# A rewritten opening: step 0's tables copied within SBUF, weight checks split, three table passes on GpSimd

### Which function is being tuned?

```python
# 1: S4-like kernel generation
dA = (1.0 + dtA / 2) / (1.0 - dtA / 2)
V = jnp.exp(jnp.log(dA)[:, :, None] * jnp.arange(L))        # powers of dA
h = 2.0 * jnp.einsum('chn,hnl->chl', C * B[None], V).real
# 2: RWKV block ("attn")
k, v, r = jnp.split(_layernorm(x, g1, b1) @ W_tm, 3, axis=-1)   # each mixed with the previous token
y, _ = _wkv(time_decay, time_first, k, v)                       # recurrence over tokens
x = x + sigmoid(r) * y
kk = _layernorm(x, g2, b2) @ W_cm                               # mixed with the previous token
x = x + rr * (jnp.square(jax.nn.relu(kk)) @ W_cp)
h = _layernorm(h + x)
# 3: feed-forward
f = silu(tlin(h, w1)) * tlin(h, w2)
f = gelu(tlin(f, h1)); f = gelu(tlin(f, h2))
h = _layernorm(h + tlin(f, w3))
```

### What was edited?

- Step 0's rows of the table (and the first token's) are copied from the table tile in SBUF straight to where they are used; the store to DRAM still happens, but step 0 doesn't read it back.
- Sixteen weight pieces are checked ahead of the first token, and six between the parts of steps 0 and 1. The order of the pieces changes: w3 before h2. Tables now lie in the space of late h2 pieces and of `hb`.
- VectorE makes passes 0 and 1. GpSimd makes passes 2, 3 and 4 with its own scratch tile, between its parts of steps 0 and 1.
- Steps 0 and 1 are written out by hand on each engine. VectorE's parts of B of chunk 0 and A of chunk 1 alternate, with the four relus ahead of the recurrence's sum.
- The first token's sigmoid becomes a tanh; some loads move from the sync queue to ScalarE's.

```diff
+        def first_table(eng, t):
+            row = tg_first[t * NS:(t + 1) * NS, 1]
+            eng.dma_start(pq[0:NS, t], row[:, :, 0:USE]).then_inc(ld_a, 16)
...
             def load_0():
-                eng.wait_ge(put_t[0], 32)
-                rows = tpq[CH - 1][NS:, (QC - 1) * REC:]
+                rows = tg_first[NS:, 0, QC - 1]
...
@@ gpsimd
                 if t == 0:
                     after(eng, a_pe, "tok1", n - 1)
-                    if isinstance(n, int) and n == 0:
-                        after(eng, o_pe, "tok", 0)
+                    if first:
+                        after(eng, o_vec, "z", 0)
                 else:
                     after(eng, g_pool, "zs0", n)
+                    if first:
+                        after(eng, o_pe, "tok", 0)
...
+            def opening():
+                eng.wait_ge(modes, 1)
+                pass_part(2, 0)
+                wait_a(0)
+                g_modes(0, 0)
+                g_modes(0, 1)
+                pass_part(2, 1)
+                pass_part(2, 2)
+                a_sum(0, 0)
+                a_sum_sq(0, 0)
+                pass_part(2, 3)
+                pass_part(2, 4)
+                a_d2(0, 0)
+                wait_a(1)
+                g_modes(1, 0)
+                g_modes(1, 1)
+                pass_part(3, 0)
+                pass_part(3, 1)
+                b_sum(0, 0)
+                a_sum(1, 1)
+                b_sum_sq(0, 0)
+                a_sum_sq(1, 1)
+                pass_part(3, 2)
+                pass_part(3, 3)
+                pass_part(3, 4)
+                wait_a(2)
+                g_modes(2, 0)
+                g_modes(2, 1)
+                a_d2(1, 1)
+                b_xx(0, 0)
+                pass_part(4, 0)
+                pass_part(4, 1)
+                pass_part(4, 2)
+                b_sum3(0, 0)
+                b_sum_sq3(0, 0)
+                pass_part(4, 3)
+                pass_part(4, 4)
@@ scalar
-            for i in range(NPIECE):
-                piece(i)
-            any_low(NPIECE - 1)
+            def opening():
+                for i in range(13):
+                    piece(i)
+                eng.wait_ge(tab, 1)
+                first_table(eng, 1)
+                for i in range(13, 16):
+                    piece(i)
+                o_x()
+                piece(16)
+                a_x(0, 0)
+                o_sq()
+                piece(17)
+                a_sq(0, 0)
+                tables(LN_EXP)
+                o_rstd()
+                a_rstd(0, 0)
+                a_prev(0, 0)
+                piece(18)
+                piece(19)
...
+                a_tanh_y(0, 0)
+                piece(20)
+                a_x(1, 1)
+                b_prev(0, 0)
+                b_sq(0, 0)
+                piece(21)
...
             def c_silu(n, m):
                 after(eng, c_pe, f"w{m}", n)
+                if isinstance(n, int) and n == 0 and m == 0:
+                    eng.wait_ge(tab_pool, 3)
@@ vector
+            def opening():
+                pass_part(1, 0)
+                pass_part(1, 1)
+                pass_part(1, 2)
+                o_v()
+                g_v(0, 0)
+                g_v(0, 1)
+                pass_part(1, 3)
+                pass_part(1, 4)
+                o_sum()
+                o_center()
...
+                b_norm(0, 0)
+                a_norm(1, 1)
+                b_relu(0, 0)
+                for j in range(3):
+                    a_mix(1, j)
+                b_relu(0, 1)
+                wkv_max(1, 1)
+                b_relu(0, 2)
+                b_relu(0, 3)
+                gather_flag()
+                wkv_sum(1, 1)
+                g_v(2, 0)
+                wkv_bb(1, 1)
+                b_res(0, 0)
+                set_flag()
+                wkv_new(1, 1)
+                wkv_aa(1, 1)
+                wkv_gap(1, 1)
+                b_center3(0, 0)
+                g_v(2, 1)
+                b_out(0, 0)
+                wkv_out(1, 1)
@@ tensor
-            for i in range(NPIECE):
-                difference(i)
-            o_tok()
+            def opening():
+                for i in range(16):
+                    difference(i)
+                o_tok()
+                a_tok(0, 0)
+                a_tok(0, 1)
+                difference(16)
+                o_mean()
+                a_mean(0, 0)
+                difference(17)
+                o_var()
+                a_var(0, 0)
+                o_kvr()
...
+                difference(18)
+                difference(19)
+                a_tok(1, 0)
+                a_tok(1, 1)
+                difference(20)
+                b_mean(0, 0)
+                a_mean(1, 1)
+                difference(21)
...
```

More of the change, by code:

```diff
@@ L262, in build @@
         lo_used = sem("lo_used")
-        put_t = [sem("put_first"), sem("put_t0"), sem("put_t1")]
+        put_t = [sem(f"put_t{i}") for i in range(len(PASSES))]
         tab = sem("tab")
+        tab_pool = sem("tab_pool")
+        modes = sem("modes")
+        ef_free = sem("ef_free")
+        su_pass = sem("su_pass")
+        ld_prm = sem("ld_prm")
         put_o = [sem("put_o0"), sem("put_o1")]
@@ L348, in build @@
                            wlo[LO_W3 + 4 * j:LO_W3 + 4 * j + 4].rearrange("m p x -> p m x"), C))
+        for c in range(FT):
+            pieces.append((h2[:, c], W_h2[:, c], wlo[LO_H2 + c:LO_W3:FT].rearrange("m p x -> p m x"), C))
         assert len(pieces) == NPIECE
@@ L373, in _, with load_c @@
         def _(eng):
-            def rotated(tile, dram):
-                eng.dma_start(tile[:, 0:QC], dram[:, QP - QC:]).then_inc(ld_w, 16)
-                eng.dma_start(tile[:, QC:], dram[:, 0:QP - QC]).then_inc(ld_w, 16)
             for t in range(2):
[L380 to L384, removed]
+                rotated(eng, EX[t * NS:(t + 1) * NS, 0], log_dt[t:t + 1, :].broadcast_to([NS, QP]))
+            rotated(eng, EX[:, 1], a_re)
             for h in range(2):
                 eng.dma_start(cin0[h * NS:(h + 1) * NS].rearrange("p r b -> p (r b)"), c_in[CH - 1, NS:, (QC - 1) * 2 * NB:]).then_inc(ld_0, 16)
+            def load_c(n):
+                x = chunk(c_in, n).rearrange("(t n) x -> n t x", t=2)
+                for h in range(2):
+                    eng.dma_start(cin[h * NS:(h + 1) * NS].rearrange("p t q r b -> p t (q r b)"), x).then_inc(ld_a, 16)
+            load_c(0)
             eng.dma_start(W_tm[:], w_tm).then_inc(ld_tm, 16)
@@ L420, in load_a @@
                     i = max(j for j in range(len(PASSES)) if sum(PASSES[:j]) <= n + 1)
[L421 to L424, removed]
+                    eng.wait_ge(put_t[i], 16 if i else 32)
+                load_c(n)
                 for t in range(2):
@@ L477, in stages @@
                     load_a(n + 1)
-                if has("B", n) and not (isinstance(n, int) and n == 1):
+                if has("B", n):
                     load_m(n - 1, 0)
@@ L516, in _ @@
             load_q(0, 1)
-            stages(0, 0)
+            eng.wait_ge(tab, 2)
             put_pass(1)
+            load_a(1)
+            eng.wait_ge(tab_pool, 1)
             put_pass(2)
-            stages(1, 1)
+            load_a(2)
+            load_m(0, 2)
+            load_m(0, 3)
+            load_q(0, 2)
+            load_q(0, 3)
+            eng.wait_ge(tab_pool, 2)
             put_pass(3)
+            eng.wait_ge(tab_pool, 3)
             put_pass(4)
@@ L524, in _ @@
             with eng.If(eng.value_load(flag_i[0:1, 0:1], min_val=0, max_val=1)):
-                for i in range(1, 3):
-                    eng.wait_ge(put_t[i], 32)
+                for i in range(3, 5):
+                    eng.wait_ge(put_t[i], 16)
                 straight(stages_low, 2)
@@ L629, in d_sum_sq, with going, did, double @@
                 eng.tensor_tensor(hs4[:], sq4[:, 0], sq4[:, 1], ALU.add).then_inc(*d_pool.step("sum_sq"))
-            wait_a(0)
-            g_modes(0, 0)
-            g_modes(0, 1)
+            k = 0
+            def going(ins):
+                nonlocal k
+                k += 1
+                ins.then_inc(su_pass, 1)
+            def did(ins):
+                going(ins)
+                eng.wait_ge(su_pass, k)
+            def double(i, at, gap, n, j):
+                m, q0, t = table(i)
+                re, im = t[:, :, at:at + n], t[:, :, at + gap:at + gap + n]
+                re2, im2 = t[:, :, at + n:at + 2 * n], t[:, :, at + gap + n:at + gap + 2 * n]
+                zr = Z[:, 0, q0:q0 + m, j:j + 1].broadcast_to([P, m, n])
+                zi = Z[:, 1, q0:q0 + m, j:j + 1].broadcast_to([P, m, n])
+                w0, w1 = (zp[:, r, 0:m * n].rearrange("p (q n) -> p q n", n=n) for r in range(2))
+                going(eng.tensor_tensor(re2, re, zr, ALU.mult))
+                going(eng.tensor_tensor(w0, im, zi, ALU.mult))
+                going(eng.tensor_tensor(im2, re, zi, ALU.mult))
+                did(eng.tensor_tensor(w1, im, zr, ALU.mult))
```

(158 more changed lines are left out.)

107 lines of the change are left out of this document (43 added, 64 removed).

### What does the profiler show before the change?

One profiled execution on the slowest core, in us unless ns is written; L12 is line 12 of the kernel. 1 busy time (PEld: TensorE's weight loads), 2 busy tenths in 40 slices (PEclk: granted clock), 3 DMA queues, 4 the chain that ended last, 5 costly groups with the idle time before them and its releaser, 6 DMA issues.

```text
span 2385.7 us, 41488 instructions
## 1 busy us (share of the span) xinstructions
PE 2266.1 (95%) x15268; PEld 2083.4 (87%) x15268; DVE 1734.3 (73%) x3259; ACT 1457.3 (61%) x2705; POOL 1078.2 (45%) x1298
## 2 busy tenths in 40 slices
PE   8457999999999999999999999999999999999997
PEld 3337999999999999999999999999999999999887
DVE  5777777777777777777777777777777777777641
ACT  7334666666665666566656666666666666656644
POOL 1213445444554444445445444554444445544433
PEclk9667999999999999999999999999999999999998
DMA  7112111111111111111111111111111011111100
GB/s 241 31 41 72 35 44 49 49 29 43 41 41 43 48 49 41 31 49 40 40 45 49 49 31 41 49 38 42 45 49 48 26 46 40 40 45 41 41 23 10
DMA packets 145119, 110.39 MB, mean 46 GB/s; under 512 B 59920, under 2 KB 137872, under 8 KB 144912
## 3 DMA queue, kind: packets, MB, share of 16 engines
q1 hardware_dynamic: 141744, 96.13, 13.9%
q10 hardware_dynamic: 3168, 11.54, 1.5%
HBM read 95.05 MB, written 12.58 MB: 45 GB/s over the span
## 4 chain that ended last, share of the span: by engine, by line
PE 58%; DVE 24%; POOL 7%; issue 6%; ACT 5%; DMA 0%; DVEq 0%; POOLq 0%; ACTq 0%
PE bank L1502 30%; PE wide L1502 28%; POOL ha L619 4%; DVE e L1209 4%; DVE kk L1295 3%; DVE kk L1298 3%; DVE mw L1206 2%; ACT L692 2%; DVE e L1258 1%; DVE e L1225 1%; POOL kk L589 1%; DVE Vt L1158 1%; DVE t L1221 1%; DVE V L1154 1%; ACT e L778 1%
## 5 line engine op out<-in xcount | busy, mean ns | idle before, releaser
L619 POOL TENSOR_TENSOR ha<-gt,ha 128x256 fp32r<-128x256 f32 x512 | 440.1, 865 | 667.8 <-ACT gt L852 437.6
L1502 PE MATMUL wide<-hb,W_h 128*128 128x256 f32 x4096 | 545.2, 289 | 3.2 <-POOL hb L619 3.2
L1502 PE MATMUL wide<-ha,W_h 128*128 128x256 f32 x4096 | 546.5, 286 | 0.0
L1502 PEld LDWEIGHTS wide<-hb,W_h 128*128 128x128 f32 x4096 | 513.5, 189 | 12.3 <-POOL hb L619 3.9
L1502 PEld LDWEIGHTS wide<-ha,W_h 128*128 128x128 f32 x4096 | 509.1, 188 | 13.0 <-POOL ha L619 8.2
L692 ACT ACT_TABLE_LOAD x295 | 378.5, 1283 | 5.3
L1502 PE MATMUL bank<-hx,W 128*128 128x256 f32 x2048 | 304.7, 294 | 10.5 <-DVE hx L1325 9.8
L1502 PEld LDWEIGHTS bank<-hx,W 128*128 128x128 f32 x2048 | 268.2, 190 | 23.6 <-DVE hx L1325 10.0
L1502 PE MATMUL bank<-kk,wcs 128*128 128x256 f32 x1024 | 248.2, 386 | 11.2 <-DVE kk L1298 7.8
L852 ACT ACTIVATE gt<-wide,prm 128x256 f32<-128x256 f32 x512 | 254.9, 498 | 0.2 <-POOL hb L619 0.2
L1502 PE MATMUL bank<-xn,wcs 128*128 128x256 f32 x1024 | 243.7, 381 | 0.0
(11 more groups left out here) (233 smaller groups left out, 3262.5 us busy)
## 6 DMA issues: line engine op xcount, KB each, us to landing
wcs<-w_cs SPq DMA_DIRECT2D x256, 256.0 KB, 3.4
st<-h ACTq DMA_DIRECT2D x16, 512.0 KB, 4.5
cin<-c_in SPq DMA_DIRECT2D x64, 128.0 KB, 2.7
out<-hres SPq DMA_DIRECT2D x32, 256.0 KB, 3.5
tpq<-tg_later SPq DMA_DIRECT2D x4, 896.0 KB, 4.3
pq<-tpq SPq DMA_DIRECT2D x64, 52.0 KB, 2.4
st<-w ACTq DMA_DIRECT2D x6, 512.0 KB, 5.6
pq<-tpq SPq DMA_DIRECT2D x64, 32.0 KB, 2.3
```

Of the source, the lines that this page charges most:

```text
L619: eng.tensor_tensor(split_to(u, 1), gt[:, u % 2], split_to(u, 0), ALU.subtract).then_inc(*c_pool.step(f"l{u}"))
L1502: return eng.matmul(out_, w, x, start=start, stop=stop, **kws)
```

### How fast was the old version?

| what | value |
|---|---|
| time, median of 3 | 2391.34 us (2389.65 to 2393.34) |
| the profiled execution's own time | 2387.61 us |
| its span | 2385.7 us |
| PE busy | 2266.1 us (95%) |
| DVE busy | 1734.3 us (73%) |
| ACT busy | 1457.3 us (61%) |
| POOL busy | 1078.2 us (45%) |
| chain that ended last | PE 58%, DVE 24%, POOL 7%, issue 6%, ACT 5% |

### What happened to the run time?

New time over old: 0.9857, so faster.

| | before | after |
|---|---|---|
| time, median | 2391.28 us (4 runs, 2389.65 to 2393.34) | 2356.88 us (4 runs, 2354.08 to 2358.17) |
| ratio, 95% interval | | 0.9857 (0.9844 to 0.987) |
| span of the profiled execution | 2385.7 us | 2352.3 us |
| feed-forward of chunk 0 starts | 197.4 us | 161.1 us |
| from there to the end of the span | 2188.3 us | 2191.2 us |

The account below looks back on a forecast made before the run. Before chunk 0's feed-forward at 197.4 us TensorE waits; afterwards it is busy. Gains 14 - 6 + 12 + 7 + 6 - 3 = 30 us, with profiled run and median 4 us apart, gave 2,360 us, range 2,346 to 2,378.

Parts of the forecast that it names:

- That only the opening counts: Chunk 0's feed-forward starts at 197.4 us; the change ends there, and the later 2,190 us are left alone.
- The split of the weight checks: Before chunk 0: 16 differences instead of 22 free 14 us; six strung between steps of chunks 0 and 1 cost 6.
- the low clock: Granted clock averaging 0.60 to 0.67 between steps of chunks 0 and 1, named in giving 6 us back for six differences.
- VectorE's passes off the chain: Opening: pass 1 into VectorE's idle time, later ones to GpSimd; 12 us in the first half, about 7 after, 3 back.
- The 7 us: End of the opening, 182.5 to 194 us: output waits behind passes 3 and 4; about 7 us of 15.56 count.
- The first half's 12 us: Before 130 us, between chunk 0's recurrence steps: 12 of 15.10 us count, pass 1 into idle time, pass 2 to GpSimd.
- GpSimd at 13 us a pass: Opening: GpSimd, 32.26 us busy in 198 us, can hold three table passes at perhaps 13 us each.
- The prediction's 3 us: GpSimd in the opening: its sums for the norms queue behind its table passes, 3 us given back.
- The relus' order: Chunk 0's channel mix: four relus ahead of the second recurrence bring the last forward from about 171 us, about 6 us.
- The copies within SBUF: Before chunk 0: a copy within SBUF and the first token's arithmetic should fit beside the sixteen differences; no separate price.
- The strongest way to slower: GpSimd takes three times as long per pass, some 120 us; norm sums and first gate wait; 2,401 us; slower 0.05.

### Why was the prediction right?

The forecast was 2,360 us with a range of 2,346 to 2,378; the kernel took 2356.88 us, ratio 0.9857 (0.9844 to 0.987). The main cause is the one argued: in the opening chunk 0 was held up by work that stood in front of its steps without belonging to them. With four parts of the rewrite undone together (all 22 weight differences ahead of chunk 0; table passes 2 to 4 on VectorE; pass 1 between chunk 0's steps; relus in their old order) the kernel took 2388.27 us, ratio 0.9994 (0.9985 to 1.0004) to the kernel before. So these four hold the whole gain, but for at most some 4 us.

**That only the opening counts: right, within what can be told.** The feed-forward of chunk 0 started 36.3 us earlier, and the time fell by 34.4. From that start to the end the kernel before took 2188.3 us and the kernel after 2191.2, but six variants of it spread from 2188.9 to 2193.3, whoever makes the passes. Where the 2 us go stays open.

**The split of the weight checks: 14 us gained, 6 given back between the steps, 8 net. This is the step that failed.** With all 22 differences ahead again the kernel took 2368.54 us, 14.3 us more than after: the early start arrives nearly whole. Six differences with their copies and sums stand on the chain for some 16 us, yet the steps between them are hardly longer: from chunk 0's token product to its feed-forward 106.0 us, against 104.7 with all of them ahead. Two ran while chunk 0 waited for VectorE, and TensorE still idled 5.19 us after them. One hid in TensorE's wait ahead of chunk 0's second norm. The last stood in that norm's way and cost 2.9 us. Behind the first two TensorE's clock was higher: the first token's 24 products took 3.0 us at a granted clock of 0.92, where they took 5.3 us at 0.50 with all differences ahead (5.3 us at 0.50 in the kernel before, too). In another run with the same two differences ahead of them they took 4.8 us at 0.57, so the higher clock isn't certain. The prediction named the low clock as a price of the strung differences. Three of the six paid it, at 3.63, 4.44 and 4.13 us instead of 2.45, two of them where little or nothing was lost, and the products behind others gained. Mean granted clock from chunk 0's product to its second centering: 0.56 before, 0.58 with all differences ahead, 0.73 after; the differences themselves are part of that mean, and chunk 0's own products of stage A were no faster (8.1 against 8.0 us). The Trainium skill's page "TensorE: Matmul & The Clock Gate", Part 1, section "What's actually happening", says that the throttled state is the default and that activity releases it. The readings of these products agree: 0.50 in the four kernels where TensorE had been mostly idle before them, 0.57 to 1.00 in the four where differences stood there.

**VectorE's passes off the chain: 12 us in the first half and 7 in the tail, less 3 for GpSimd; about right in sum, the first half somewhat too high.** The 7 us were the tail, where passes 3 and 4 stood ahead of the last normalization: from the third centering (the mean subtracted, the start of that normalization) to the feed-forward 17.0 us before, 9.4 after, and 17.0 with passes 2 to 4 back on VectorE. The first half's 12 us were ascribed to passes 1 and 2. The runs give pass 1's move into idle time 3.4 us by the times and 5.9 by the traces, and pass 2's move to GpSimd 3.2 to 4.3 us in two pairs of runs, net of what GpSimd costs. Passes 2 to 4 back on VectorE cost 15.3 us, of which some 5 were a new wait of that variant: a weight piece for the store of table 2, which lies where that piece goes.

**GpSimd at 13 us a pass: too low, and nearly harmless.** It took 57.6 us for three passes, 19.2 each, where VectorE takes 30.65 / 4 = 7.7. It could hold them, since it is busy 90.28 us of 163. The prediction's 3 us were for norm sums that queue behind passes. Chunk 0's first sum did, by 1.9 us (58.5 to 60.4 us), but the product that takes it stood behind a difference anyway. What GpSimd did cost is that it slows VectorE, which the prediction didn't see: from chunk 0's first centering to the running maximum of its recurrence the kernel after took 19.1 us, and with the passes on VectorE 17.1 us, although one part of a pass then stood in between. The profile's last chain, which runs through GpSimd's last pass up to the first gate (the feed-forward's first silu), overstates this one: the gate came 2.5 us after the feed-forward's start, and 2.1 us in the run without GpSimd's passes, so that wait is worth 0.4 us.

**The relus' order: 6 us; right.** With the old order alone put back the kernel took 2361.21 us, 6.9 us more than after, known to about 5 us, and the feed-forward started 5.4 us later, 0.8 of them there before any relu.

**The copies within SBUF.** The prediction gave them no price of their own. Read back through DRAM, chunk 0's product started at 61.4 us instead of 55.1 and the kernel took 2360.81 us, 5.7 more. This is inside the split's 14 us and not a gain beside it: the kernel with the four parts undone kept the copies and took the time of the kernel before.

The strongest way to slower, GpSimd at three times the guess and both norms behind it, didn't come about: it was at one and a half times.

The sum of 30 us fell 4.4 us short, close to the 6 us that the split didn't give back; the other terms came out within a few us, and the single runs can't be read more finely than that.

### What carries over to other kernels?

Work that must be done at some time, but which the first tile doesn't need (weight checks, later tables), belongs between the first tile's steps and not ahead of them, on whichever engine waits there; on TensorE the products behind such filler ran at a granted clock of 0.57 to 1.00 here, and at 0.50 without it, though little of that reached the next step. One piece put in the way of a norm cost 2.9 us. Count a moved piece only where it stands in the way of the next step: here VectorE's passes cost 7.6 us ahead of the last norm, and a whole pass, 7.7 us of VectorE, cost 3.2 to 4.3 us between chunk 0's recurrence steps. And before a slower engine takes over a task, look at what it shares with the one relieved, and at which loads wait for its space.

### What was new of the hardware?

VectorE's instructions with two inputs from SBUF are slower while GpSimd works. In the kernel after, VectorE's instructions during GpSimd's passes (instructions that write or read `xn`, up to 163 us; ns min/median/max, first and last start):

```profile
L1349 DVE TENSOR_SCALAR xn<-xn,prm x4: 577/700/881, 70.4 to 121.8; 128x256 f32<-128x256 f32 x4
L1341 DVE TENSOR_TENSOR xn<-xw,bank x2: 689/689/689, 61.9 to 107.0; 128x512 f32<-128x512 f32 x2
L1346 DVE SCALAR_TENSOR_TENSOR xn<-xn,t x2: 984/987/990, 69.4 to 120.3; 128x512 f32<-128x512 f32 x2
...
L1450 DVE SCALAR_TENSOR_TENSOR rr<-xn,prm,rr x2: 709/800/892, 117.0 to 117.6; 128x256 f32<-128x256 f32 x2
```

and the same with the passes on VectorE:

```profile
L1335 DVE TENSOR_SCALAR xn<-xn,prm x4: 406/408/412, 69.5 to 127.1; 128x256 f32<-128x256 f32 x4
L1327 DVE TENSOR_TENSOR xn<-xw,bank x2: 680/684/689, 62.1 to 115.2; 128x512 f32<-128x512 f32 x2
L1332 DVE SCALAR_TENSOR_TENSOR xn<-xn,t x2: 691/692/693, 68.8 to 126.0; 128x512 f32<-128x512 f32 x2
...
L1436 DVE SCALAR_TENSOR_TENSOR rr<-xn,prm,rr x2: 480/483/486, 123.8 to 124.2; 128x256 f32<-128x256 f32 x2
```

Instructions with two tensors from SBUF went from 692 to 987 ns and from 483 to 800; the one with its second tensor in PSUM (`bank`) stayed at 689, also at 107.0 us, where GpSimd ran a sum (0.73 us from 106.85). Of the other direction there is one pair in the kernel after: a 128x112 step of a pass took 1.36 us on GpSimd from 98.62 us, while VectorE's scan ran from 98.28 to 99.76 us, and the same step of another pass 0.42 us from 66.90 us, beside short instructions of VectorE. The Trainium skill's page "SBUF — State Buffer", section "Who interferes with whom", says that a VectorE instruction with two SBUF inputs contends with a GpSimd instruction that reads SBUF, and that some one-input operations do so in a two-port mode. The numbers agree for two inputs; the one-input operation here went from 408 to 700 ns too, but no run shows in which mode it ran.
